# A vision tower on one core: the first MLP pair's attention output moved into the last attention pair

### What does this kernel compute?

```python
h = patches(x) @ W + b                                   # 64 x 36 tokens
h = concat([cls_tok, h], axis=1)                         # 64 x 37 x 256
# attention block on x = _layernorm(h), added to h
xn = _ln(x) * norm1_w + norm1_b
q, k, v = xn @ wq + bq, xn @ wk + bk, xn @ wv + bv       # 16 heads of 16
ret = (q @ k.T * hd ** -0.5 * Dmat) @ v                  # Dmat: causal decay of each head
gn = (ret - mu) / sqrt(var + EPS) * gn_w + gn_b          # mu, var over each head's 16
x = x + (silu(xn @ wg + bg) * gn) @ wo + bo
u, g = split((_ln(x) * norm2_w + norm2_b) @ w_in + b_in) # 2 x 682
h = h + x + silu(u) * g @ w_out + b_out
# mixture of experts on x = _layernorm(h), added to h
scores = sigmoid(x @ gate_w.T) + gate_bias               # 64 experts, 6 of 4 groups of 8
shared = silu(x @ sg_w.T) * (x @ su_w.T) @ sd_w.T
routed = sum over the 6 of topk_w * (silu(x @ eg) * (x @ eu)) @ ed
return h + shared + routed
```

### What was edited?

The preparation of the first MLP pair (pair 0) is moved into the attention's last pair on ScalarE, TensorE and VectorE; on TensorE its first three `mlp_in` steps stand around the last `expand_factors`. `heads_turned(p)` waits for the heads of its own 256 tokens and not for all. So that both can be in flight, `attn_out` writes bank 4 and not 6, the routing logits bank 6 and not 4, and `x2` and `su` lie in the attention's weights `wqk` and not in a scores buffer. The last `heads_normed` stands behind the first `hidden` on VectorE. GpSimd's program is unchanged.

```diff
@@ -150,8 +150,7 @@
         wo = carve([128, 2, D])
         gw = carve([128, 2, NE])
         q0, q1 = (carve([128, 16 * TP]) for b in range(2))
-        scores_at = [carve([128, 4, 4, TP]) for u in range(2)]
-        ss = [s_[0:TP, :, :, :] for s_ in scores_at]
+        ss = [carve([TP, 4, 4, TP]) for u in range(2)]
         xT = carve([128, 2, 256])
         gs = carve([128, 512])
         rows = carve([TP, len(ROWS), D])
@@ -198,9 +197,9 @@
         pat = [gateT[:, :, :].rearrange("p a b -> p (a b)")[:, u * KP * TP:(u + 1) * KP * TP].rearrange("p (k t) -> p k t", k=KP)
                for u in range(PATS)]
         hT = q0[:, 0:NM * 256].rearrange("p (j t) -> p j t", j=NM)
-        ss1 = scores_at[1][:, :, :, :].rearrange("p r i t -> p (r i t)")
-        x2 = ss1[:, 0:2 * D].rearrange("p (a n) -> p a n", a=2)
-        su = [ss1[:, 512 + u * 256:768 + u * 256] for u in range(2)]
+        wflat = wqk[:, :, :, :].rearrange("p k j n -> p (k j n)")
+        x2 = wflat[:, 0:2 * D].rearrange("p (a n) -> p a n", a=2)
+        su = [wflat[:, 512 + u * 256:768 + u * 256] for u in range(2)]
         xfT, gx, gh = (q1[:, j * 512:(j + 1) * 512].rearrange("p (k t) -> p k t", k=2) for j in range(3))
 
 
@@ -586,9 +585,12 @@
 
             def heads_turned(p):
 
-                if p >= 1:
+                at, c = p * 256, cols(p)
+                if p == 0:
+                    act.wait_ge(S["scores_done"], 8 * (NPAIR - 1))
+                else:
                     act.wait_ge(S["gh_ready"], p)
-                at, c = p * 256, cols(p)
+                act.wait_ge(S["n_ready"], min(NPAIR, -(-(at + c) // (2 * TP))))
                 for k in range(2):
                     act.activation(gx[:, k, 0:c], nT[:, k, at:at + c], ACT.Identity, bias=col("gnb", k), scale=col("gnw", k))
                 act.activation(gs[:, :].rearrange("p (k t) -> p k t", k=2)[:, :, 0:c], gateT[:, :, at:at + c],
@@ -628,7 +630,7 @@
                 act.wait_ge(S["logits_done"], q + 1)
                 if q >= 1:
                     act.wait_ge(S["choice_step"], CHOICE_STEPS * (q - 1) + 1)
-                act.activation(sig[0:n, 0:w, :].rearrange("p a b -> p (a b)"), bank[4][0:n, 0:w * NE], ACT.Sigmoid).then_inc(S["sig_ready"], 1)
+                act.activation(sig[0:n, 0:w, :].rearrange("p a b -> p (a b)"), bank[6][0:n, 0:w * NE], ACT.Sigmoid).then_inc(S["sig_ready"], 1)
 
             def stages35(s):
                 if has(s, 0):
@@ -650,10 +652,14 @@
             act.wait_ge(S["prep"], 5)
             act.wait_ge(S["spread_done"], 1)
             act.activation(expand[:, :, :].rearrange("p a c -> p (a c)"), bank[7][0:32, :], ACT.Copy).then_inc(S["expand_ready"], 1)
-            for p in range(-1, NPAIR + 1):
+            for p in range(-1, NPAIR):
                 stage2(p)
-            act.wait_ge(S["n_ready"], NPAIR)
-            stages35(-1)
+                if p == NPAIR - 2:
+                    heads_turned(0)
+            squares(NPAIR - 1)
+            deviations(NPAIR - 1)
+            x2_turned(0)
+            factors_turned(NPAIR - 1)
             for s_ in range(NQ + 1):
                 stages35(s_)
 
@@ -872,16 +878,20 @@
 
             def attn_out(p):
                 pe.wait_ge(S["gh_ready"], p + 1)
-                if p >= 1:
+                if p == 0:
+                    pe.wait_ge(S["v_ready"], NPAIR)
+                else:
                     pe.wait_ge(S["x1_ready"], p)
                 for u, n in tiles(p):
                     for k in range(2):
-                        ins = mm(bank[6][0:n, u * D:(u + 1) * D], gh[:, k, u * 128:u * 128 + n], wo[:, k, :], k == 0, k == 1)
+                        ins = mm(bank[4][0:n, u * D:(u + 1) * D], gh[:, k, u * 128:u * 128 + n], wo[:, k, :], k == 0, k == 1)
                 ins.then_inc(S["wo_done"], 1)
 
             def turn_x2(p):
                 pe.wait_ge(S["x2_ready"], p + 1)
-                if p >= 1:
+                if p == 0:
+                    pe.wait_ge(S["gate_read"], NPAIR)
+                else:
                     pe.wait_ge(S["x2T_ready"], p)
                 turn(bank[5], x2, p).then_inc(S["x2T_done"], 1)
 
@@ -922,7 +932,7 @@
                 pe.wait_ge(S["xfT_ready"], q + 1)
                 for u, n in tiles(q):
                     for k in range(2):
-                        ins = mm(bank[4][0:n, u * NE:(u + 1) * NE], xfT[:, k, u * 128:u * 128 + n], gw[:, k, :], k == 0, k == 1)
+                        ins = mm(bank[6][0:n, u * NE:(u + 1) * NE], xfT[:, k, u * 128:u * 128 + n], gw[:, k, :], k == 0, k == 1)
                 ins.then_inc(S["logits_done"], 1)
 
             def place(q):
@@ -936,11 +946,11 @@
                 ins.then_inc(S["pos_done"], 1)
 
             def stages35(s):
-                if has(s, 0):
+                if has(s, 0) and s > 0:
                     mlp_in(s, 0)
                 if has(s, -3):
                     place(s - 3)
-                if has(s, 0):
+                if has(s, 0) and s > 0:
                     mlp_in(s, 1)
                     mlp_in(s, 2)
                 if has(s, 1):
@@ -958,10 +968,25 @@
                     turn_x2(s + 1)
                 if has(s, 0):
                     mlp_out(s, 1)
-            for p in range(-2, NPAIR + 1):
+            for p in range(-2, NPAIR - 1):
                 stage2(p)
-            pe.wait_ge(S["n_ready"], NPAIR)
-            stages35(-1)
+            p = NPAIR - 1
+            scores(p, 0)
+            retain(p - 1, 1)
+            variances(p - 1)
+            scores(p, 1)
+            retain(p, 0)
+            attn_out(0)
+            turn_factors(p - 1)
+            expand_factors(p - 1)
+            retain(p, 1)
+            variances(p)
+            turn_x2(0)
+            turn_factors(p)
+            mlp_in(0, 0)
+            mlp_in(0, 1)
+            expand_factors(p)
+            mlp_in(0, 2)
             for s_ in range(NQ + 3):
                 stages35(s_)
 
@@ -1171,7 +1196,7 @@
 
                 dve.wait_ge(rows_back[p % 2], 64 * (p // 2) + 32 * len(tiles(p)))
                 dve.wait_ge(S["wo_done"], p + 1)
-                dve.tensor_tensor(two(x, p), bank_two(bank[6], p), two(x, p), ALU.add).then_inc(S["x1_ready"], 1)
+                dve.tensor_tensor(two(x, p), bank_two(bank[4], p), two(x, p), ALU.add).then_inc(S["x1_ready"], 1)
                 moments(x, st_x, mv_x, p, "x1_ready", "x1_stats", "x1_moments")
                 dve.tensor_tensor(two(h, p), two(h, p), two(x, p), ALU.add).then_inc(S["hx_ready"], 1)
 
@@ -1295,6 +1320,8 @@
                     mlp_added(s - 1)
                 if has(s, 0):
                     hidden(s, 0)
+                if s == 0:
+                    heads_normed(NPAIR - 1)
                 if has(s, 1):
                     gate_heads(s + 1)
                 if has(s, -1):
@@ -1323,12 +1350,20 @@
                     choice_kept(s - 2)
             mask_queries()
             destinations()
-            for p in range(-2, NPAIR + 1):
+            for p in range(-2, NPAIR - 1):
                 if 2 * p + 4 <= FIRST < 2 * p + 6:
                     dve.wait_ge(S["norms_ready"], 2)
                 stage2(p)
             settle(dve)
-            stages35(-1)
+            p = NPAIR - 1
+            decay_scores(p, 0)
+            factors_inverted(p - 1)
+            gate_heads(0)
+            decay_scores(p, 1)
+            heads_normed(p - 1)
+            attended(0)
+            x2_normed(0)
+            factors_inverted(p)
             for s_ in range(NQ + 3):
                 stages35(s_)
```

### What did one profiled run look like?

How to read it: one execution, slowest core, us unless ns; L and a number is a source line. 1 busy time by engine, 2 the same in 40 slices (tenths; PEclk the granted TensorE clock), 3 DMA queues, 4 the chain that set the end, 5 groups by cost and what they waited for, 6 DMA issues and landing times.

```text
span 838.6 us, 16619 instructions
## 1 busy us (share of the span) xinstructions
PE 732.0 (87%) x5214; PEld 641.5 (76%) x5214; DVE 424.5 (51%) x1525; ACT 336.2 (40%) x848; POOL 348.6 (42%) x415
## 2 busy tenths in 40 slices
PE   4997999999679999999951089999999999997875
PEld 3876888888558888888741078999999999996664
DVE  0335665665325477767648034444444444444786
ACT  0002544444213444455410046666666666662000
POOL 1036212211001127777777626666666666663000
PEclk9998999999679999999965579999999999999997
DMA  5889632322000002222222646677776665555783
GB/s 166 272 231 302 166 95 83 94 83 85 7 0 1 1 15 89 94 89 88 95 101 102 195 113 182 183 222 221 222 242 173 183 171 158 170 146 193 258 270 116
DMA packets 77578, 119.00 MB, mean 142 GB/s; under 512 B 12972, under 2 KB 60597, under 8 KB 77494
## 3 DMA queue, kind: packets, MB, share of 16 engines
q1 hardware_dynamic: 33024, 57.73, 22.3%
q10 hardware_dynamic: 30742, 29.99, 13.5%
q0 software_dynamic: 13728, 30.24, 10.2%
HBM read 126.20 MB, written 54.92 MB: 216 GB/s over the span
## 4 chain that ended last, share of the span: by engine, by line
PE 64%; issue 11%; POOL 10%; DMA 7%; DVE 4%; ACT 2%; ACTq 1%; POOLq 0%; SPq 0%; DVEq 0%
PE bank L717 61%; POOL y_tok L510 6%; DMA y_tok<-W 4%; POOL x_slots L486 4%; DMA W<-in_patches 2%; PE bank L982 2%; PE bank L870 1%; DVE W L1425 1%; PE bank L754 1%; ACTq L686 1%; DVE W L1433 1%; ACT W L709 1%; DMA W<-y_tok 0%; ACT W L677 0%; ACTq L682 0%
## 5 line engine op out<-in xcount | busy, mean ns | idle before, releaser
L717 PE MATMUL bank<-W 128*128 128x128 f32 (+14 forms) x4723 | 705.1, 326 | 51.6 <-DVE W L1425 16.5
L717 PEld LDWEIGHTS bank<-W 128*128 128x128 f32 (+9 forms) x4723 | 600.0, 177 | 135.0 <-issue 24.7
L510 POOL DMA_INDIRECT y_tok<-W x174 | 169.1, 972 | 116.8 <-issue 77.7
L486 POOL DMA_INDIRECT x_slots<-W x114 | 112.5, 987 | 35.2 <-issue 33.2
L1388 DVE TENSOR_TENSOR W<-bank,W 128x128 f32<-128x128 f32 x174 | 50.8, 292 | 146.5 <-ACT W L669 145.2
L677 ACT ACTIVATE W<-bank,W 128x256 f32<-128x256 f32 x174 | 82.4, 474 | 92.5 <-PE bank L717 68.6
L982 PE MATMUL bank<-W 128*128 128x128 f32 x348 | 67.5, 276 | 23.8 <-DMA W<-x_slots 23.8
L663 ACT ACTIVATE W<-bank 128x256 f32<-128x256 f32 x174 | 66.7, 384 | 46.0 <-issue 45.7
L982 PEld LDWEIGHTS bank<-W 128*128 128x128 f32 x348 | 44.0, 142 | 24.6 <-issue 23.9
L473 POOL TENSOR_TENSOR W<-W 128x2 f32<-128x2 f32 (+1 forms) x20 | 7.2, 360 | 116.2 <-DVE W L1167 116.2
L1116 DVE TENSOR_TENSOR W<-bank,W 111x444 f32<-111x444 f32 x88 | 48.4, 612 | 12.3 <-PE bank L717 12.3
(11 more groups left out here) (152 smaller groups left out, 492.6 us busy)
## 6 DMA issues: line engine op xcount, KB each, us to landing
W<-in_moe SPq DMA_DIRECT2D x174, 384.0 KB
W<-x_slots ACTq DMA_DIRECT2D x174, 137.0 KB
W<-y_tok SPq DMA_DIRECT2D x18, 768.0 KB, 5.6
x_slots<-W SPq DMA_DIRECT2D x1, 8768.0 KB, 35.2
W<-in_patches SPq DMA_DIRECT2D x22, 333.0 KB, 6.5
y_tok<-W POOLq DMA_INDIRECT x174
x_rows<-W SPq DMA_DIRECT2D x22, 111.0 KB
h_rows<-W SPq DMA_DIRECT2D x22, 111.0 KB
```

Of the source, the lines that this page charges most:

```text
L486: pool.indirect_dma_start(x_slots, bass.IndirectOffsetOnAxis(ap=slot_i[0:n, t, k:k + 1], axis=0), x[0:n, t, :], None, bounds_check=NE * CA ...
L510: pool.indirect_dma_start(y_tok, bass.IndirectOffsetOnAxis(ap=idx_y[:, b // 2 % EXTRA, b % 2:b % 2 + 1], axis=0), ys[b % YRING], None, bou ...
L717: return pe.matmul(out_, lhsT, rhs, start=start, stop=stop)
```

### What were the times without the change?

| | |
|---|---|
| median of 3 runs | 836.66 us (835.38 to 838.38) |
| profiled execution | 840.38 us, its span 838.6 us |
| TensorE (PE) busy | 732.0 us, 87% |
| VectorE (DVE) | 424.5 us, 51% |
| GpSimd (POOL) | 348.6 us, 42% |
| ScalarE (ACT) | 336.2 us, 40% |
| chain that ended last | PE 64%, issue 11%, POOL 10%, DMA 7%, DVE 4% |
| mean granted TensorE clock | 0.932 |

### What was expected?

The prediction took a serial chain on attention pair 10 as the bound: 14.7 us less 4.9 of remaining TensorE work leaves 9.8, less 0.3 for a table load gives 9.5 us gained, so 827.2 us, range 823.5 to 831.5.

### What happened to the run time?

Faster: a run takes 1.3% less time than it did.

The changed kernel takes 825.20 us (median of 4 runs, 823.98 to 826.87) against 836.05 us for the kernel before on the same chip (4 runs, 835.38 to 838.38): a ratio of 0.9867, 95% interval 0.9837 to 0.9896, or 10.85 us less.

What follows compares the result with a forecast made beforehand.

Steps and rivals of the forecast that it cites:

- A serial chain, not throughput, bounds this stretch: Around attention pair 10: a serial chain binds, no engine's throughput; TensorE is busy 1.91 of 5 us from 225 to 230.
- The sum, 14.7 us of waits less 4.9 us of TensorE work less 0.3: Last factors' expansion to MLP matmuls, 14.7 us, less projection and transpose, 4.9, less a table load, 0.3: 9.5 us gain.
- the clock to fall as before: TensorE in the woven stretch: the granted clock was expected to fall as before, with the projection priced at 3.77 us.
- should the clock hold: TensorE at 1.00 through the woven stretch: projection about 1.9 us, 3 us more won; not expected.
- ScalarE has room for gx, load and silu ahead of the squares: ScalarE idles 3.58 us before pair 9's squares; gx, load and silu need about 3.0, so the squares are not held up.
- the 0.3 us taken off for the second: ScalarE's second table load, 1.28 us, lies mostly under TensorE's work, so only 0.3 us is charged.
- The gain is passed on behind the MLP: Behind the stretch: 9.5 us passes on, as later pairs are bound by TensorE and the scatter starts with their choices.
- Slower through a longer half clock in the first MLP pairs: First MLP pairs stay at 0.50 longer, scatter starts no earlier: about 840 us; slower by over 0.3% had chance 0.02.

### Why was the prediction right?

**Main cause.** The first MLP pair's preparation (gx and silu, gating, output projection, residual, second norm, transpose) was taken off a serial chain of waits and laid beside the last attention pair's own chain. The stretch measured here runs from the squares of attention pair 9 on ScalarE to the last scatter of the routing. With unused matmuls added to hold TensorE's granted clock at 1.00 in both orders, the changed, woven order is 8.6 us shorter in it (248.4 against 257.0 us). A second part is the clock. In the woven order TensorE's longest gap ahead of the MLP is 1.62 us and not 4.66, and it was at half clock for some 7 us there, where the old order's typical profile has some 24 (220.2 to 244.1 us). Over all runs the median of the mean granted clock rose from 0.936 to 0.945. At the clock each order really gets, the stretch is 11.9 us shorter (250.9 against 262.8, the old order taken from the run with only the new banks and buffers), so about 3.4 us are the clock's. Each of these stretches is one profile: with the other profile of the old order, where it took 265.4 us, the clock's part is 5.9 us, so its size is less sure than that of the waits. The measured gain is 10.85 us (836.05 to 825.20, ratio 0.9867, 0.9837 to 0.9896).

| pair 9's squares to last scatter, us | clock as it falls | clock held at 1.00 | cost of the clock |
|---|---|---|---|
| old order | 262.8 | 257.0 | 5.9 |
| woven order | 250.9 | 248.4 | 2.5 |

Differences here and above are taken before rounding.

**A serial chain, not throughput, bounds this stretch: right.** In the old order the MLP's matmuls began 27.0 to 29.5 us after pair 9's squares; woven, 14.1 us after. Moving only gx, silu and gating early won 4.4 us by the medians (833.46 against 837.84, ratio 0.9945), though the clock still fell.

**The sum, 14.7 us of waits less 4.9 us of TensorE work less 0.3: right in kind, low by the clock.** It gave 9.5 us and 827.2 us; measured were 10.85 and 825.20. The step that missed is that the prediction expected the clock to fall as before. It charged the projection at the half-clock price of 3.77 us, while in the woven order the clock was still 1.00 then and until 225.4 us, and the projection took 2.00 us. The prediction also said that, should the clock hold, the projection would cost about 1.9 us and 3 us more would be won, and did not expect this. The clock held only for a part of the stretch, and the 3 us had no working behind them beyond the 1.9 us of the projection, so that the clock's part came out near 3 is in part luck.

The waits themselves were put a little too high. At equal clock the MLP's matmuls begin 13.7 us after the squares in the woven order and 23.5 in the old one, 9.8 us sooner, which is the size of 14.7 - 4.9; but only 8.6 us of it reach the last scatter. An estimate of the rest: the last expansion of factors, 1.15 us at full clock, stood ahead of the MLP in the old order and stands behind its first two steps in the new one. No run isolates that. So the 9.5 us came near the 10.85 because waits put too high and a clock gain put at nothing worked against each other.

**ScalarE has room for gx, load and silu ahead of the squares: right.** They end 0.66 us before the squares start. A second table load of 1.28 us did come, at 214.95 us, and a third, which the prediction did not count, at 228.18. Neither is on the chain of the changed kernel, so the 0.3 us taken off for the second were not owed; the second was on the chain in the run with only gx, silu and gating early. The Trainium skill (ScalarE: Activation LUTs, "What ACT_TABLE_LOAD costs") gives about 1283 ns for a load and about 2.66 us in all for a switch with its drain. The trace agrees with the first, 1.28; the load starts as gx ends, and silu starts 1.30 us after it (211.37 to 212.67), so here the measurement decides against the second.

**The gain is passed on behind the MLP: right.** Counted from the squares the last scatter came 11.9 us earlier, and the part behind it, 357 to 362 us in all these profiles, shows no order that would take it back.

**Slower through a longer half clock in the first MLP pairs: did not happen.** In the woven order the clock was at 0.50 for less time and not more, from about 225 to 232 us, and the MLP's first steps paid for most of it: of the 2.5 us that the held clock saves there, under 0.5 us show by the start of the MLP (14.1 against 13.7 us).

**New banks and buffers by themselves give nothing that shows:** 836.27 against 837.84 us, ratio 0.9984 (0.9959 to 1.001), which leaves room for 3.4 us at most. **The finer wait**, by which gx of later MLP pairs waits for the heads of its own tokens and not for all, was not separable by time (ratio 0.986 without it, 0.9867 with it); the trace without it showed 3.40 us of wait on ScalarE and some 1.5 us in the stretch.

### What carries over to other kernels?

Where one stage ends in a serial chain and the next begins with one, look at what the second needs first: if that was ready long before, its head can be laid beside the first one's tail, and the gain is the stretch's waits, less the work that stays on the shared queue. Price that work at both clock levels, and ask whether the weaving itself fills the gaps: with the gaps filled, the clock stayed at 1.00 here. Before a local gain is read from two profiles, take a second profile of the old order: here the same order differed by 2.5 us in that stretch. The mean granted clock of every run tells which profile is the typical one.

### What did the runs show of the hardware?

The granted clock fell at different moments in two profiles of the same order: at 215.5 us before, and near 220.2 us with only the banks changed, with squares at 212.15 and 212.23 us and the same order of work on TensorE. In both, the engine's longest idle between the squares and the fall was only 1.09 us, and the gap of 4.66 us came after it; what made the clock fall when it did isn't shown. The stretch with the earlier fall is 2.5 us longer, and this is part of why the profiled executions differ by 14.2 us and the medians by 10.85. The Trainium skill (TensorE: Matmul & The Clock Gate, "What's actually happening") says that the activity monitor's window is free-running, so that one kernel has differing numbers of slow matmuls at its start from run to run. These two profiles differ likewise, in the middle of a kernel, though they can't show the cause.

Unused matmuls in idle gaps paid for themselves: 24 in the old order gave 5.5 us (832.30 against 837.84). Nine in the woven order made the stretch 2.5 us shorter and gave 820.42 us; the ratio, 0.9819 (0.9765 to 0.9874), overlaps that of the change, so by time that last gain is not settled.
